# A fused linear attention and mixture-of-experts block: another order of TensorE's work between scores and outputs, another PSUM start for two accumulators, and unit 7's weight split on GpSimd

### What is the reference?

```python
# attention: 16 heads of 8, causal linear attention in chunks
q = (elu(q) + 1) * scale;  k = elu(k) + 1
attn = einsum('bhld,bhmd->bhlm', qi, ki) * causal
num  = einsum('bhlm,bhme->bhle', attn, vi) + einsum('bhld,bhde->bhle', qi, S)
den  = attn.sum(-1) + einsum('bhld,bhd->bhl', qi, Z)
S = S + einsum('bhmd,bhme->bhde', ki, vi);  Z = Z + ki.sum(axis=2)
out = num / maximum(den, 1e-6) @ W_out.T
x = layernorm(x + out)
# experts: 64 of width 88, sigmoid router with 8 groups (4 kept), top 8, and a shared MLP of width 176
scores = sigmoid(x @ gate_w.T)
routed = einsum('eth,te->th', silu(x @ Wg.T) * (x @ Wu.T) @ Wd.T, rw)
x = layernorm(x + routed + shared)
```

### Which lines change?

Tile 0's numerators are begun by a matmul of zeros of their own and then take tile 0's scores ahead of the chunk states. The 512-column matmul of zeros that began all of bank 1 is dropped; denominators and both outputs start with their own first matmul. The product of `wo` and `centre` goes behind the scores and the transposes. Denominators, the residual of tile 0 and the terms of the carried state `sm0` follow the chunk states, then tile 1's scores, then the terms of `sma` for both tiles. The wait for `mean` moves to its first use. GpSimd casts unit 7's high part in ScalarE's place and waits for `x1l` ahead of unit 6's subtraction. Transfers of weight units from the fourth on wait until the third one before them has landed.

```diff
--- before.py
+++ after.py
@@ -40,10 +40,11 @@
 FUTURE = -1.0e30
 
 NARROW = 2
-POOL_UPPER = (2, 3, 4, 5, 6)
+POOL_UPPER = (2, 3, 4, 5, 6, 7)
 EARLY = 8
 W_SLOTS, H_SLOTS, SIL_SLOTS, U_BANKS = 8, 12, 4, 3
 LAST = UNITS - 1
+IN_FLIGHT, PACED = 3, UNITS
 
 A_X = 0
 A_WQ = A_X + OWN
@@ -204,6 +205,8 @@
             sp.dma_start(in_router[:, :], router_in).then_inc(s_in_router, 16)
             sp.wait_ge(s_in_a, 16)
             for u in range(UNITS):
+                if IN_FLIGHT <= u < PACED:
+                    sp.wait_ge(s_raw[u - IN_FLIGHT], 16)
                 sp.dma_start(raw[:, u, :], w_units[u]).then_inc(s_raw[u], 16)
             sp.wait_ge(s_yo, 1)
             sp.dma_start(out[:, 0, :], yo[:, 0, :]).then_inc(s_out, 16)
@@ -278,6 +281,8 @@
 
             for u in POOL_UPPER:
                 upper_weights(u)
+                if u == POOL_UPPER[-2]:
+                    pool.wait_ge(s_x1l, TILES)
                 lower_weights(u)
             for u in range(POOL_UPPER[-1] + 1, UNITS):
                 lower_weights(u)
@@ -352,13 +357,12 @@
 
             silu(0)
             silu(1)
-            split(7)
+            split(8)
             silu(2)
-            split(8)
+            split(9)
             silu(3)
-            split(9)
+            split(10)
             silu(4)
-            split(10)
             silu(5)
             silu(6)
             act.wait_ge(s_rtt, 1)
@@ -615,14 +619,7 @@
             for c in range(CHUNKS):
                 last = mm(vdb[:, E * c:E * c + E], xd[:, c].rearrange("p n k -> p (n k)"), wv, start=True, stop=True, skip_group_check=True)
             last.then_inc(s_vd_p, 1)
-            pe.wait_ge(s_idle, 1)
-            pe.wait_ge(s_fq, 1)
-            mm(bank[:, 1, :].rearrange("p (k c) -> p k c", k=4), idle[:, :],
-               idle[:, :].unsqueeze(1).to_broadcast([P, 4, P]), start=True, stop=False, skip_group_check=True)
             pe.wait_ge(s_fk, 1)
-            pe.wait_ge(s_made, MADE["centre"])
-            mm(kwb[:, 0:P], wo, centre[:, :], start=True, stop=True, skip_group_check=True)
-
             pe.wait_ge(s_qxv, 1)
             pe.wait_ge(s_qxa, 2)
             pe.wait_ge(s_qxp, 1)
@@ -646,8 +643,9 @@
             last.then_inc(s_st, 1)
             pe.wait_ge(s_fkd, 1)
             for c in range(CHUNKS - 1):
-                last = transpose(kwb[:, P + P * c:2 * P + P * c], fkd[:, c].rearrange("p n k -> p (n k)"), ident[:, :])
-            last.then_inc(s_kt, 1)
+                transpose(kwb[:, P + P * c:2 * P + P * c], fkd[:, c].rearrange("p n k -> p (n k)"), ident[:, :])
+            pe.wait_ge(s_made, MADE["centre"])
+            mm(kwb[:, 0:P], wo, centre[:, :], start=True, stop=True, skip_group_check=True).then_inc(s_kt, 1)
 
             def attended(t):
                 for c in (2 * t, 2 * t + 1):
@@ -662,7 +660,7 @@
                           skip_group_check=True)
 
             def residual(t):
-                return mm(yb[t], centre[:, :], x_own[t], start=(t == 1), stop=False, skip_group_check=True)
+                return mm(yb[t], centre[:, :], x_own[t], start=True, stop=False, skip_group_check=True)
 
             def output(t):
                 pe.wait_ge(s_ao, t + 1)
@@ -672,33 +670,33 @@
                 pe.wait_ge(s_sq, t + 1)
                 mm(varb[t], mean[:, :], sq[:, t, :], start=True, stop=True, skip_group_check=True).then_inc(s_var, 1)
 
-            residual(0)
-            pe.wait_ge(s_prod, 1)
-            mm(denb, bown[:, :], prod[:, :], start=False, stop=True, skip_group_check=True).then_inc(s_den, 1)
-            pe.wait_ge(s_sm0, 1)
+            pe.wait_ge(s_idle, 1)
             pe.wait_ge(s_vd, 1)
-            for t in range(TILES):
-                carried(t, sm0[:, :], 0, True)
+            mm(numt[0], idle[:, :], idle[:, :], start=True, stop=False, skip_group_check=True)
+            pe.wait_ge(s_vx, 2)
+            pe.wait_ge(s_att_a, 1)
+            pe.wait_ge(s_att_v, 1)
+            attended(0)
             pe.wait_ge(s_kw, 1)
             for n, chunks in ((0, (0,)), (1, (0, 1)), (2, (2,))):
                 for c in chunks:
                     mm(partb[:, P * n:P * n + P], kw[:, 1 + c, :], vd[:, c, :], start=(c == chunks[0]),
                        stop=(c == chunks[-1]), skip_group_check=True)
             residual(1).then_inc(s_states, 1)
-            pe.wait_ge(s_vx, 2)
-            pe.wait_ge(s_att_a, 1)
-            pe.wait_ge(s_att_v, 1)
-            attended(0)
-            pe.wait_ge(s_sma, 1)
-            carried(0, sma[:, 0, :], 1).then_inc(s_num, 1)
+            pe.wait_ge(s_prod, 1)
+            mm(denb, bown[:, :], prod[:, :], start=True, stop=True, skip_group_check=True)
+            residual(0).then_inc(s_den, 1)
+            pe.wait_ge(s_sm0, 1)
+            carried(0, sm0[:, :], 0)
+            carried(1, sm0[:, :], 0, True)
             pe.wait_ge(s_att_a, 2)
             pe.wait_ge(s_att_v, 2)
             attended(1)
+            pe.wait_ge(s_sma, 1)
+            carried(0, sma[:, 0, :], 1).then_inc(s_num, 1)
             carried(1, sma[:, 1, :], 0)
             carried(1, sma[:, 2, :], 1).then_inc(s_num, 1)
-            pe.wait_ge(s_set, SET["mean"])
             output(0)
-            output(1)
 
             def narrow(u, t, part, tokens):
 
@@ -709,9 +707,11 @@
                               tokens[:, P * t:P * t + P], start=True, stop=True, skip_group_check=True)
                 return last
 
+            output(1)
             pe.wait_ge(s_yt, 1)
             pe.wait_ge(s_raw[0], 16)
             narrow(0, 0, 1, yt)
+            pe.wait_ge(s_set, SET["mean"])
             variance(0)
             pe.wait_ge(s_yt, 2)
             narrow(0, 1, 1, yt).then_inc(s_u, 1)
```

### Where does the old version spend its time?

The page is one execution under the profiler, slowest core; times in us unless marked ns, Lnnn a source line. Parts: engine busy times, 40 slices in busy tenths (PEclk is TensorE's granted clock), DMA queues, the critical chain, the costliest instruction groups (busy, mean ns, idle before and its releaser), DMA issues.

```text
span 80.0 us, 2065 instructions; the slowest of 8 cores (78.0 to 80.0 us)
## 1 busy us (share of the span) xinstructions
PE 72.2 (90%) x676; PEld 67.4 (84%) x676; DVE 49.8 (62%) x121; ACT 34.3 (43%) x67; POOL 35.7 (45%) x45
## 2 busy tenths in 40 slices
PE   4999989889988798899999999999999999999900
PEld 1279878779978697799999999999999999999900
DVE  3428892234898997999996163556655655663170
ACT  4116573048894712770505325533355222119040
POOL 4924638999949830296062360566544400000000
PEclk9999999999999999999999999999999999999999
DMA  0859989999999999940000000000000000000002
GB/s 0 244 88 267 286 244 258 319 337 321 347 333 332 308 341 304 344 168 16 0 0 0 0 8 0 4 0 0 0 0 0 8 0 0 0 0 0 0 8 66
DMA packets 4042, 9.90 MB, mean 124 GB/s; under 512 B 448, under 2 KB 832, under 8 KB 4032
## 3 DMA queue, kind: packets, MB, share of 16 engines
q1 hardware_dynamic: 3888, 9.70, 39.1%
q10 hardware_dynamic: 144, 0.07, 0.3%
HBM read 9.64 MB, written 0.13 MB: 122 GB/s over the span
## 4 chain that ended last, share of the span: by engine, by line
PE 69%; DVE 15%; issue 8%; ACT 3%; DVEq 1%; ACTq 0%
PE bank L772 25%; PE bank L741 10%; PE bank L742 9%; PE bank L745 9%; PE bank L708 4%; PE bank L597 2%; PE bank L601 2%; PE bank L661 2%; DVE sfc L494 2%; DVE gsort L499 1%; DVE hid L473 1%; DVE choice L522 1%; PE bank L685 1%; PE bank L606 1%; DVE yo L582 1%
## 5 line engine op out<-in xcount | busy, mean ns | idle before, releaser
L276 POOL TENSOR_TENSOR wl<-raw,wh 128x512 fp32r<-128x512 f32 x21 | 26.7, 1280 | 21.0 <-ACT wh L345 20.3
L741 PE MATMUL bank<-x1h,wh 128*128 128x256 f32 x84 | 25.4, 303 | 1.6 <-DVE hid L473 1.6
L351 ACT ACTIVATE sil<-bank 128x512 f32<-128x512 f32 x23 | 13.6, 597 | 27.6 <-PE bank L745 27.5
L742 PE MATMUL bank<-x1h,wl 128*128 128x256 f32 x84 | 23.8, 284 | 0.0
L745 PE MATMUL bank<-x1l,wh 128*128 128x256 f32 x84 | 23.8, 284 | 0.0
L772 PE MATMUL bank<-raw,hid 128*128 128x128 f32 x184 | 23.1, 275 | 0.0
L772 PEld LDWEIGHTS bank<-raw,hid 128*128 128x128 f32 x184 | 21.9, 192 | 0.2 <-issue 0.2
L741 PEld LDWEIGHTS bank<-x1h,wh 128*128 128x128 f32 x84 | 16.0, 190 | 2.1 <-issue 2.1
L475 DVE TENSOR_TENSOR bank<-bank,sil 128x512 f32<-128x512 f32 x14 | 9.8, 698 | 10.9 <-ACT sil L351 10.9
L745 PEld LDWEIGHTS bank<-x1l,wh 128*128 128x128 f32 x84 | 15.9, 190 | 0.0
L742 PEld LDWEIGHTS bank<-x1h,wl 128*128 128x128 f32 x84 | 15.9, 190 | 0.0
(11 more groups left out here) (128 smaller groups left out, 74.6 us busy)
## 6 DMA issues: line engine op xcount, KB each, us to landing
raw<-w_units SPq DMA_DIRECT2D x23, 384.0 KB, 13.1
in_a<-a_in SPq DMA_DIRECT2D x1, 259.0 KB, 2.9
in_b<-b_in SPq DMA_DIRECT2D x1, 256.0 KB, 3.2
in_router<-router_in SPq DMA_DIRECT2D x1, 64.0 KB, 3.8
out<-yo SPq DMA_DIRECT2D x1, 64.0 KB, 1.7
out<-yo ACTq DMA_DIRECT2D x1, 64.0 KB, 1.6
```

The lines of the kernel that those rows point to most:

```text
L276: G.tensor_tensor(wl[:, u % W_SLOTS, :], raw[:, u, 0:GU], wh[:, u % W_SLOTS, :].bitcast(f32), ALU.subtract).then_inc(s_wl, 1)
L351: S.activation(sil[:, u % SIL_SLOTS, :], gbank(u), ACT.Silu).then_inc(s_sil, 1)
L741: mm(own, big, x1h[:, :], start=True, stop=False, skip_group_check=True)
L742: mm(own, small, x1h[:, :], start=False, stop=False, skip_group_check=True)
```

### What were the times without the change?

| | |
|---|---|
| median of 3 runs | 81.56 us (80.88 to 81.85) |
| the profiled execution | 81.52 us |
| its span, slowest core | 80.0 us (cores: 78.0 to 80.0) |
| PE busy | 72.2 us (90%) |
| DVE busy | 49.8 us (62%) |
| ACT busy | 34.3 us (43%) |
| POOL busy | 35.7 us (45%) |
| chain that ended last | PE 69%, DVE 15%, issue 8%, ACT 3% |
| `raw` transfers | 23 of 384 KB, median 13.1 us from issue to landing |

### Did it help?

Faster: a run takes 0.66% less time than it did.

The changed kernel took 80.91 us (median of 16 runs, 80.56 to 81.54), the kernel before 81.6 us in 16 runs beside it: ratio 0.9934, interval 0.9909 to 0.9958. The ratio leaves out runs in which one die ran slower at a lower granted clock, so it isn't the quotient of the two medians. The medians differ by 0.69 us, where 1.2 us were forecast; the ratio stands for 0.66% where 1.5% were forecast. The spans of the profiled cores tell more than the median: 78.0 to 80.0 us before, 78.5 to 79.3 us after. Seven of the eight stayed or grew, core 3 the most, from 78.0 to 78.9 us, and only core 1, the slowest of before, became shorter, from 80.0 to 79.0 us.

The account below looks back on a forecast made before the run. Until 35 us a chain bound by waits (numerators, outputs, layer norm, router) sets the time; 0.95 us from attention plus the router's share gave 0.95 to 1.6, say 1.2 us: 81.56 - 1.2 = 80.35 us, between 79.5 and 81.3 us.

Parts of the forecast that it names:

- both steps that the 1.2 us were added up from: Ahead of 35 us: attention's end 0.95 us earlier, and `sfc` about 1.1 us earlier; lead taken as 0.95 to 1.6 us.
- the case that had 0.25: Whole kernel: a time within 1% of the kernel before, chance 0.25.
- Attention's end 0.95 us earlier: Tile 0's scores first on TensorE: second numerator at 15.0 instead of 15.85 us, second output near 15.5 instead of 16.46 us.
- `sfc` slips in ahead of unit 6's subtraction: Router: GpSimd's wait for `x1l` holds that subtraction, so `sfc` should come ahead of it, about 1.1 us earlier.
- the last stretch is only shifted: From about 35 us to the end TensorE has no gap, so the change can only bring that stretch forward.
- three transfers in flight are enough: Weight transfers: pacing them to three in flight leaves them far ahead of use.
- Unit 7's cast was priced as a cost of 0.6 us: Giving this cast to GpSimd costs 0.6 us on an engine whose result is needed only near 30 us.
- The rival named in the prediction: Router: unit 6's subtraction still precedes `sfc`, GpSimd's longer run blocks `masked` too; 81.7 us; within 1% had 0.25.

### Why was the prediction right in direction and wrong in its sum?

The forecast was 80.35 us, 1.2 us faster, between 79.5 and 81.3 us; measured were 80.91 us, 0.69 us faster (ratio 0.9934). The direction was right and the time lies inside the range, but that is luck in part: both steps that the 1.2 us were added up from failed, and the gain came by another way. The forecast gave 0.68 to a gain of over 1%; the measured 0.66% is in the case that had 0.25.

**The main cause.** GpSimd's part of the change (unit 7's cast moved from ScalarE to GpSimd, and a wait for `x1l`, the low part of the normalized tokens, ahead of unit 6's subtraction) carries the gain. Put into the kernel before by itself it gave a ratio of 0.993 on one chip and 0.9968 on another, while TensorE's new order alone gave 1.0012 and the paced transfers alone (three in flight) 0.9994. What it does is to take the worst case away from the slowest core. Three router steps on VectorE, `sfc`, `masked` and `choice` (the scores with their bias, the same masked to the groups kept, and a copy of these with 0 added), cannot run while GpSimd runs a subtraction of the weight split. On the slowest core of before, three subtractions ran in a row and the fourth came late (27.46 us), as it waited for ScalarE's cast of unit 10. `sfc` had been blocked there, `masked` then met one subtraction and `choice` the late one: 1.21, 1.26 and 1.00 us where they take 0.29, 0.29 and 0.22 us with GpSimd idle. Of the 32 cores in the four profiled executions that left unit 7's cast to ScalarE and GpSimd free to run, `sfc` took 0.95 us or more on 11, and ten of these took 11.2 to 11.6 us from the logits' matmul to the expanded weights `rwd`, which is called the long case below; the other 21 cores and the eleventh took 9.55 to 10.3 us. With the cast on GpSimd, ScalarE's later casts come one place sooner, the subtractions of units 7 to 10 mostly follow each other (22.99 to 28.04 us on the slowest core of after), and in the six profiled executions with it none of 48 cores took over 10.96 us.

The blocking itself was shown by keeping GpSimd idle during these steps: on seven of eight cores they took 0.80 us together instead of 1.63 to 3.47 us, the router took 8.75 to 9.19 us on all eight instead of 9.9 to 11.44 us, and the kernel ran at a ratio of 0.989.

**How far this is shown.** That the blocking is real, and that the long case is gone with the cast on GpSimd, is shown. That this alone makes the metric smaller is argued, from spans. In the runs behind the ratios, 88 of 512 core spans of the kernel before were above 79.5 us, and 20 of 296 of the kernels with the cast on GpSimd and the transfers as before. The whole difference lies in cores with a mean granted TensorE clock of 0.985 or more (1.00 is full speed): 44 of 179 before, 1 of 161 with the cast on GpSimd. Among cores below 0.985 it was 44 of 333 and 19 of 135, the same share. So a run gains little when such a core is its slowest. That may be why the cast alone, which also removes the long case, gave only 0.998 (0.9957 to 1.0004) and 0.9991 (0.9963 to 1.0018) on two chips, no gain clear of the noise: in 16 of its 21 runs the slowest core had a lower clock. It may also be that the cast needs the wait beside it; the cast alone was never timed on the chip where both together gave 0.993. On that chip the runs with both had 1.3 cores of lower clock on average and the kernel before beside them 4.7, but this is not the gain: where the slowest core had a clock of 0.985 or more, the median was 80.87 us in 5 runs against 81.51 us in 14.

The Trainium skill, in "SBUF — State Buffer", section "SBUF: two separate sides", says that VectorE and GpSimd share a pair of SBUF ports under an exclusive lock, which is held for the whole instruction and which VectorE needs for operations in a two-port mode, and for those with two SBUF inputs when the GpSimd operation reads SBUF. The rows agree: the subtractions read SBUF, `sfc` and `masked` have two SBUF inputs and grew from 0.28 us to as much as 1.4 us, while the products, which read PSUM and SBUF, stayed at 0.67 to 0.69 us beside the same subtractions. `choice`, with one SBUF input, was blocked too, 0.22 us with GpSimd idle and up to 1.26 us otherwise; whether it ran in a two-port mode no run here shows.

**Attention's end 0.95 us earlier: wrong, and this was the sum's largest sure term.** The prediction had every operand ready from 10.6 us on, 3.8 us of matmuls and 0.3 us of tail, the second numerator at 15.0 us (its own terms give 14.7 us) and the second output near 15.5 us. On the slowest core of after, TensorE's own work (state, transposes, the product of `wo` and `centre`) held it until 11.06 us, 0.46 us beyond the start assumed; it waited 0.20 us for `kw`; and the matmuls with their tail took 4.5 us, 0.4 us more than 4.1 us. So the second numerator was out at 15.76 us, against 15.84 us before. With TensorE's part alone the second division came 7.27 to 7.52 us after the first score matmul instead of 7.47 to 7.73 us, 0.2 us earlier. The first division, which the prediction left out, moved 0.5 us back, as tile 0's last numerator now stands behind tile 1's scores. The next matmul needs tile 0's output copied: it started at 17.05 us on the slowest core of after, at 16.77 us on that of before. So the logits came 0.2 us later after the first score matmul than before. The two matmuls gone ahead of the scores made up for that on some cores only: from the first matmul on the doubled tokens to the first score 1.23 us (7.37 to 8.60 us) instead of 1.42 us (7.45 to 8.87 us) on cores with a like start, but 1.65 us in both kernels on cores that reached that point before about 6.7 us. Worth in all: nothing instead of 0.95 us, as the ratio of 1.0012 (0.998 to 1.0043) for TensorE's part alone says.

**`sfc` slips in ahead of unit 6's subtraction: wrong, the reverse happened.** The wait for `x1l` ended at 20.73 us, the subtraction began at 20.94 us, and `sfc`, which needs ScalarE's tanh, started only at 21.43 us: it took 0.94 us instead of 0.28. It was blocked on six of eight cores after, and on two before. With this wait alone the kernel had a ratio of 1.0024 (0.9997 to 1.0052). The 1.1 us that the prediction put on this step did not come this way (with the 0.95 us of attention they make 2.05 us, of which it carried on 0.95 to 1.6 us without a reason); the slowest core won its 1 us because all three steps, `sfc`, `masked` and `choice`, were blocked for less (2.50 instead of 3.47 us together).

**One core stood for all: what the reading hid.** The rows of the kernel before that the prediction worked from, `sfc` with 1.21 us and `masked` with 1.26 us, are of the slowest core, the only one of eight in the long case. The prediction took what this core could win for what every core would. In truth the usual core lost 0.55 us in the router (9.9 to 10.5 us) while the worst one won 1 us, and then another core was the slowest: the longest profiled span went from 80.0 to 79.3 us, and the metric came down by 0.69 us.

**Right:** that the last stretch is only shifted (44.5 to 44.9 us from the first down matmul to the end on every core, before and after); that three transfers in flight are enough, as a unit now lands 4.7 us after issue instead of 13.1 us and the pacing alone left the time at a ratio of 0.9994. Unit 7's cast was priced as a cost of 0.6 us that nothing waits for; the prediction didn't see that moving it also moves ScalarE's later casts, and with them the late subtraction.

**The rival named in the prediction**, in which a longer run of GpSimd blocks the router's steps and the routing comes no earlier, describes most cores rightly: `sfc` was blocked by unit 6's subtraction on six of eight, and the router took longer than before on the seven that had not been in the long case. Its price, 81.7 us, does not hold, as the metric looks at the slowest core, and that one won.

**Open:** whether the wait for `x1l` adds anything to the cast. Together they gave 0.9968, the cast alone 0.9991, on one chip, with intervals that overlap; and the changed kernel without the wait took 80.92 us (ratio 0.9944) with the cast, the new order and the pacing in it. Open too is why the time of the paced kernels stands up to 2.64 us above the longest span, where 1.5 us is usual: with the pacing alone the longest span was 0.4 us shorter than before and the time was the same.

### What carries over to other kernels?

Where the metric is the slowest of several cores, read the same rows on every core before pricing them: a row of the slowest core can be a rare meeting of two engines, and a change that makes most cores a little worse and none of them bad can be a gain. A producer with slack (here GpSimd's weight split) shouldn't be released just ahead of a short step on the critical chain that it blocks; tie its start to the end of that step (here the kernel with GpSimd held until `sfc` and `rwd` were written took 80.47 us, less than the changed kernel's 80.91 us). When two tiles' results are moved together, the chain goes on with the first one, so its delay counts, not the second one's.

### What did the runs show of the hardware?

A VectorE step that finds GpSimd in a run of subtractions gets in between two of them: `masked` took 0.86 us instead of 0.29 us in the middle of the run of four (22.99 to 28.04 us), and wasn't blocked until its end. In no profiled core did `sfc` or `masked` take over 1.43 us, so each waited for at most one subtraction of 1.28 us.

The granted clock, on a scale where 1.00 is the upper level of 2.4 GHz and 0.50 the lower of 1.2 GHz, fell to 0.82 between 25 and 35 us and to 0.89 between 35 and 45 us on core 0 when GpSimd was held back and TensorE had no gap from 20 us on, and was 1.00 again from 45 us, with TensorE just as busy. All eight cores were at a mean of 0.954 to 0.968 in that execution. In other profiled executions two or four cores were, always in pairs of neighbours: cores 2 and 3 (0.969 and 0.978) with the transfers paced alone, cores 4 to 7 (0.956 to 0.968) with the cast alone; in timed runs of the kernel before it happened as well. On core 0 it came with a last stretch 1.1 us longer than before (45.7 for 44.6 us).

The Trainium skill, in "TensorE: Matmul & The Clock Gate", section "Seeing it yourself", tells of a current limit that takes a whole die to 13/16 of the clock (0.81) when three of its cores run dense matmuls, and holds it while the load lasts. The level agrees with the lowest stretches here. That only two cores of a die fell in some executions does not agree, nor that the clock came back to 1.00 under full load. What released it is open: the weight transfers had ended before (DMA share 0.96 from 25 to 35 us, then 0.01), but no run here separates the two.
